# Demand-issued input tiles, look-ahead statistics, eight gate banks, two last rows added by GpSimd, and idle matmuls at the start

## The edit

Six things are changed.

- All input tiles are loaded by SyncE's queue, each when its buffer is free; before, the first eight were in GpSimd's queue, between the pieces of Wq. The first four pieces of Wq wait until half of tile 0 has landed, and the second unit of Wq waits for four normalised tiles.
- VectorE takes the statistics of tile i+1 before it normalises tile i, and ScalarE takes a tile's square root before it copies out the transpose of the tile before it. The sigmoid and logarithm of `beta` move from the start to behind the sixteenth group of q.
- TensorE runs 130 small matmuls (128x128x128, the identity with itself, result unused) before the first transpose, and 24 after each of the first two transposes.
- The gate projection uses eight PSUM banks from its ninth group on, where it had four.
- In the last chunk ScalarE takes the statistics of the first two rows, where it took three; the third row's go to VectorE.
- Of those two rows, x2 is read back from `y` into SBUF, GpSimd adds it in four pieces per row, and SyncE stores them. Before, they were added by an accumulating DMA.

```diff
 X3_LATE = (3, 7)
+def g_bank(i):
+    return i % 4 if i < 8 else (i - 4) % 8
 def gu_group(off):
...
 LAST = 2 * NCH - 1
-FIRST_SCALE = ((2, 3), (3, 1), (4, 2))
+FIRST_SCALE = ((2, 1), (3, 2))
 FFN_FREE = [12, 16, 28, 32, 64, 64]
...
     mn = mm_reg[:, 1024:2048].rearrange("p (j t) -> p j t", j=2)
-    terms = big2[:][:, 0:2 * D].bitcast(F32)
+    first_x2 = big2[:][:, 0:4 * D].bitcast(F32).rearrange("p (k t) -> p k t", k=2)
+    terms = big2[:][:, 4 * D:5 * D]
     hT = big2[:][:, 12 * D:16 * D].rearrange("p (i t) -> p i t", i=8)
...
     xin_in = [sem(f"xin{i}_in") for i in range(3)]
-    xin_first = [sem(f"xin{i}_first_in") for i in range(3)]
     xres_in = [sem(f"xres{i}_in") for i in range(3)]
...
     x3_in = [sem(f"x3_{i}_in") for i in range(2)]
+    first_in = [sem(f"first{i}_in") for i in range(2)]
+    first_out = [sem(f"first{i}_out") for i in range(2)]
     y_out = [sem(f"y{i}_out") for i in range(8)]
     def xin_slot(i):
-        return i % 3 if i < NT else i % 2
-    FIRST = 8
+        return i % 3 if i < NT else (i + 1) % 2
     def xin_sem(i):
-        return xin_first[xin_slot(i)] if i < FIRST else xin_in[xin_slot(i)]
+        return xin_in[xin_slot(i)]
     def xin_landed(i):
-        return 16 * sum(1 for k in range(0 if i < FIRST else FIRST, i + 1) if xin_slot(k) == xin_slot(i))
+        return 16 * sum(1 for k in range(i + 1) if xin_slot(k) == xin_slot(i))
     def xin_src(i):
...
     def sync_program(s):
+        s.dma_start(out=xin[0][:, 0], in_=xin_src(0)[:, 0]).then_inc(sem("xin_half_in"), 16)
+        s.dma_start(out=xin[0][:, 1], in_=xin_src(0)[:, 1]).then_inc(xin_sem(0), 16)
+        s.dma_start(out=xin[1], in_=xin_src(1)).then_inc(xin_sem(1), 16)
         s.dma_start(out=lam_bc[:], in_=bass.AP(beta_d.tensor, beta_d.offset, [[0, 128], [1, NH]])).then_inc(
...
         s.dma_start(out=lnb[:], in_=lnb_d).then_inc(sem("lnb_in"), 16)
-        for i in range(FIRST, 2 * NT):
-            s.wait_ge(sem("xn_ready"), NT if i in (16, 17) else i - 2 if i < NT else i - 1)
+        s.dma_start(out=xin[2], in_=xin_src(2)).then_inc(xin_sem(2), 16)
+        for i in range(3, 2 * NT):
+            s.wait_ge(sem("xn_ready"), i - 2 if i <= NT else i - 1)
             s.dma_start(out=xin[xin_slot(i)], in_=xin_src(i)).then_inc(xin_sem(i), 16)
...
             s.dma_start(out=fm[:, tl, :, :].rearrange("p h q -> p (h q)"), in_=s_x3[tl]).then_inc(x3_in[tl // 4], 16)
+        for b in range(4):
+            s.wait_ge(x2_out[b], X2_ALL[b])
+        s.wait_ge(sem("f_full"), 64 * LAST + 32)
+        for k in range(2):
+            s.dma_start(out=first_x2[:, k, :], in_=y_d[(8 + k) * 128:(9 + k) * 128, :]).then_inc(first_in[k], 16)
         s.wait_ge(x2_out[o_row(NT - 1)], x2_stored(NT - 1))
...
         s.dma_start(out=h_reg, in_=y_d[(NT - 1) * 128:NT * 128, :]).then_inc(sem("last_in"), 16)
+        for k in range(2):
+            s.wait_ge(sem("first_added"), 4 * (k + 1))
+            s.dma_start(out=y_d[(8 + k) * 128:(9 + k) * 128, :], in_=acc[:, k, :]).then_inc(first_out[k], 16)
         for n in range(4):
...
         for tl in range(8):
-            s.wait_ge(y_out[tl], 32 if tl < 7 else 16)
+            s.wait_ge(y_out[tl], 32 if 2 <= tl < 7 else 16)
+        s.wait_ge(first_out[0], 16)
+        s.wait_ge(first_out[1], 16)
         s.wait_ge(sem("last_out"), 64)
...
                             in_=src[:, q * PIECE:(q + 1) * PIECE]).then_inc(w_in[s][q], 16)
-        def load_x(i):
-            if i >= 3:
-                g.wait_ge(sem("xn_ready"), i - 2)
-            if i == 0:
-                g.dma_start(out=xin[0][:, 0], in_=xin_src(0)[:, 0]).then_inc(sem("xin_half_in"), 16)
-                g.dma_start(out=xin[0][:, 1], in_=xin_src(0)[:, 1]).then_inc(xin_sem(0), 16)
-                return
-            g.dma_start(out=xin[xin_slot(i)], in_=xin_src(i)).then_inc(xin_sem(i), 16)
         def load_head(hl):
...
                         in_=wq_d[0][:, hl * PIECE:(hl + 1) * PIECE]).then_inc(w_in[0][hl], 16)
-        load_x(0)
-        load_x(1)
         iota_f = two[:, 0, 0:128]
...
                allow_small_or_imprecise_dtypes=True).then_inc(sem("iota_ready"), 1)
-        load_x(2)
-        load_head(0)
-        load_head(1)
-        load_x(3)
-        load_head(2)
-        load_x(4)
-        load_head(3)
-        load_x(5)
-        load_x(6)
-        load_x(7)
+        g.wait_ge(sem("xin_half_in"), 16)
+        for hl in range(4):
+            load_head(hl)
         for u in range(1, 16):
-            if u == 2:
+            if u == 1:
+                g.wait_ge(sem("xn_ready"), 4)
+            elif u == 2:
                 g.wait_ge(sem("xn_ready"), 12)
...
             load_unit(attn_slot(u), (wq_d, wv_d, wg_d, wo_d)[u // 4][u % 4])
+        def add_row(half, tl, ready):
+            g.wait_ge(sem("y_ready"), ready)
+            n = 8 * half + tl
+            g.dma_start(out=y_d[n * 128:(n + 1) * 128, :], in_=acc[:, tl, :],
+                        accum_op=ALU.add).then_inc(y_out[tl], 16)
+        def add_here(k, pieces):
+            for n in pieces:
+                cols = slice(512 * n, 512 * (n + 1))
+                g.tensor_tensor(acc[:, k, cols], acc[:, k, cols], first_x2[:, k, cols],
+                                ALU.add).then_inc(sem("first_added"), 1)
         def add_rows(half):
...
                 g.wait_ge(x2_out[b], X2_ALL[b])
-            for tl in range(8 if half == 0 else 7):
-                n = 8 * half + tl
-                g.wait_ge(sem("y_ready"), n + 1)
-                g.dma_start(out=y_d[n * 128:(n + 1) * 128, :], in_=acc[:, tl, :],
-                            accum_op=ALU.add).then_inc(y_out[tl], 16)
+            for tl in range(8):
+                add_row(half, tl, 8 * half + tl + 1)
         for f in range(2 * NCH * 6):
...
             load_unit(ffn_slot(f), (fg_d if r in (0, 2) else fu_d if r in (1, 3) else fd_d)[b])
-        add_rows(1)
+        g.wait_ge(sem("y_ready"), 9)
+        g.wait_ge(first_in[0], 16)
+        add_here(0, range(4))
+        add_row(1, 2, 10)
+        g.wait_ge(sem("y_ready"), 11)
+        g.wait_ge(first_in[1], 16)
+        add_here(1, (0, 1))
+        add_row(1, 3, 12)
+        add_here(1, (2, 3))
+        for tl in range(4, 7):
+            add_row(1, tl, 8 + tl + 1)
     def vector_program(v):
...
         v.tensor_single_scalar(ident[:], two[:, 0, 0:128], c_zero[:, 0:1], ALU.is_equal).then_inc(sem("ident_ready"), 1)
-        v.wait_ge(sem("lam_ln"), 1)
-        v.tensor_scalar_max(loglam[:], loglam[:], c_n87[:, 0:1]).then_inc(sem("lam_clamped"), 1)
-        for i in range(2 * NT):
+        def x_stats(i):
             row = xin[xin_slot(i)]
-            par = lns[0] % 2
-            def landed(n):
+            for n in range(4):
                 if i == 0 and n == 0:
...
                     v.wait_ge(xin_sem(i), xin_landed(i))
-            stats([row[:, n // 2, n % 2, :] for n in range(4)], landed)
+                done(v.bn_stats(stats6[i % 2][:, 6 * n:6 * n + 6], row[:, n // 2, n % 2, :]))
+            aggregate()
+        def x_norm(i):
+            v.wait_ge(sem("sd_ready"), i + 1)
+            done(v.reciprocal(rstd[i % 2][:], sd[i % 2][:]))
+            settle()
+            v.wait_ge(sem("mv_ready"), i + 1)
             if i < NT:
...
                 v.wait_ge(sem("xb_mm"), i - NT - 1)
-            v.tensor_scalar(xn[xn_slot(i)], row, mv[par][:, 0:1], rstd[par][:],
+            v.tensor_scalar(xn[xn_slot(i)], xin[xin_slot(i)], mv[i % 2][:, 0:1], rstd[i % 2][:],
                             ALU.subtract, ALU.mult).then_inc(sem("xn_ready"), 1)
+        x_stats(0)
+        for i in range(2 * NT):
+            if 1 <= i < 2 * NT - 1:
+                x_stats(i + 1)
+            x_norm(i)
+            if i == 0:
+                x_stats(1)
+            if i == NT + 1:
+                v.wait_ge(sem("lam_ln"), 1)
+                v.tensor_scalar_max(loglam[:], loglam[:], c_n87[:, 0:1]).then_inc(sem("lam_clamped"), 1)
         v.wait_ge(sem("xn_ready"), 2 * NT)
...
                         first_scale(FIRST_SCALE.index((tl, n)))
-                    if c == NCH - 1 and not (ch == LAST and tl < 3):
+                    if c == NCH - 1 and not (ch == LAST and tl < 2):
                         v.wait_ge(sem("acc_done"), d + 1)
                         done(v.bn_stats(stats6[lns[0] % 2][:, 6 * n:6 * n + 6], dst))
-                        if n == 0 and tl >= (4 if ch == LAST else 1):
+                        if n == 0 and tl >= (3 if ch == LAST else 1):
                             last_scale(8 * half + tl - 1)
-                if c == NCH - 1 and not (ch == LAST and tl < 3):
+                if c == NCH - 1 and not (ch == LAST and tl < 2):
                     aggregate()
...
             a.activation(sd[par][:], mv[par][:, 1:2], AF.Sqrt, bias=c_eps[:, 0:1]).then_inc(sem("sd_ready"), 1)
-        a.wait_ge(sem("beta_in"), 16)
-        done(a.activation(lam_bc[:], lam_bc[:], AF.Sigmoid))
-        settle()
```

(79 more changed lines are left out.)

## What the kernel has to compute

```python
# x: (4, 4096, 2048) f32; Wq, Wv, Wg, Wo: 2048 x 2048; w_gate, w_up: 2048 x 8192; w_down: 8192 x 2048
x = x + layernorm(attn(layernorm(x)))
x = x + layernorm(ffn(layernorm(x)))

def attn(x):                       # 16 heads of 128
    q, v = x @ Wq, x @ Wv
    state[t] = sigmoid(beta) * state[t - 1] + v[t]      # per head, along the sequence
    y = layernorm(q * state) * ln_g + ln_b
    return (y * silu(x @ Wg)) @ Wo

def ffn(x):
    h = silu(x @ w_gate) * (x @ w_up)
    h = keep_2_largest_abs_of_every_4(h)
    return h @ w_down
```

## Where the time went without the edit

| what | us |
|---|---|
| median of 3 runs | 3671.93 |
| lowest, highest | 3667.84, 4140.45 |
| the profiled execution's own time | 3669.66 |
| its span in the trace, slowest core (core 5) | 3668.1 |
| spans of the eight cores | 3652.2 to 3668.1 |
| TensorE matmuls busy | 3598.4 (98%) |
| VectorE busy | 1776.2 (48%) |
| ScalarE busy | 571.1 (16%) |
| GpSimd busy | 256.2 (7%) |

### One profiled run, no edit

The page is one execution under the profiler, slowest core; times in us unless marked ns, Lnnn a source line. Parts: engine busy times, 40 slices in busy tenths (PEclk is TensorE's granted clock), DMA queues, the critical chain, the costliest instruction groups (busy, mean ns, idle before and its releaser), DMA issues.

```text
span 3668.1 us, 45292 instructions; the slowest of 8 cores (3652.2 to 3668.1 us)
## 1 busy us (share of the span) xinstructions
PE 3598.4 (98%) x17808; PEld 1672.5 (46%) x17808; DVE 1776.2 (48%) x2268; ACT 571.1 (16%) x769; POOL 256.2 (7%) x478
## 2 busy tenths in 40 slices
PE   6999999999999999999999999999999999999997
PEld 5444444444444444444444444444444444444443
DVE  5356978647644435343444435543433434343435
ACT  3311121123310101101010101201010101101013
POOL 1000000000000000000000000100000000000000
PEclk8999999999999999999999999999999999999998
DMA  8563131366754544525454536935455535535345
GB/s 205 127 174 47 24 47 24 47 140 178 206 95 71 92 65 74 92 46 92 69 84 78 91 60 134 163 59 92 63 85 83 84 62 85 83 56 92 57 82 103
DMA packets 81103, 331.16 MB, mean 90 GB/s; under 512 B 9216, under 2 KB 9216, under 8 KB 71424
## 3 DMA queue, kind: packets, MB, share of 16 engines
q0 software_dynamic: 68224, 259.03, 43.9%
q1 hardware_dynamic: 12672, 69.24, 5.8%
HBM read 525.36 MB, written 37.75 MB: 154 GB/s over the span
## 4 chain that ended last, share of the span: by engine, by line
PE 94%; DMA 2%; DVE 2%; ACT 1%; issue 1%; POOL 0%; DVEq 0%; ACTq 0%; SPq 0%; POOLq 0%
PE ps L1071 48%; PE ps L1085 23%; PE ps L887 11%; PE ps L1030 5%; PE ps L898 5%; DMA big<-x 1%; PE ps L923 1%; PE ps L872 1%; DMA ring<-Wq 0%; DVE w L543 0%; DMA w<-x 0%; DVE stats L425 0%; DVE big L653 0%; DVE big L566 0%; ACT big L711 0%
## 5 line engine op out<-in xcount | busy, mean ns | idle before, releaser
L1071 PE MATMUL ps<-big,ring 128*128 128x512 bf16 x6016 | 1304.7, 379 | 0.0
L1071 PEld LDWEIGHTS ps<-big,ring 128*128 128x128 bf16 x6016 | 588.6, 98 | 709.9
L1085 PE MATMUL ps<-ring,big 128*128 128x512 bf16 x3072 | 706.1, 379 | 0.0
L615 DVE TENSOR_TENSOR big<-ps,work 128x512 f32<-128x512 f32 x256 | 177.1, 692 | 1011.6 <-PE ps L1071 1009.7
L1085 PEld LDWEIGHTS ps<-ring,big 128*128 128x128 bf16 x3072 | 300.6, 98 | 362.5
L887 PE MATMUL ps<-big,ring 128*128 128x512 bf16 x2048 | 443.2, 379 | 1.9 <-ACT work L774 1.9
L653 DVE TENSOR_TENSOR big<-big,ps 128x512 f32<-128x512 f32 x448 | 296.3, 683 | 272.7 <-PE ps L1085 272.7
L1071 PE MATMUL ps<-big,w 128*128 128x512 bf16 x1920 | 419.3, 379 | 0.0
L831 ACT ACTIVATE work<-ps 128x512 f32<-128x512 f32 x256 | 142.2, 598 | 1361.9 <-PE ps L1071 1033.1
L887 PEld LDWEIGHTS ps<-big,ring 128*128 128x128 bf16 x2048 | 199.9, 98 | 243.6 <-issue 3.8
L1071 PEld LDWEIGHTS ps<-big,w 128*128 128x128 bf16 x1920 | 187.9, 98 | 226.5
(11 more groups left out here) (123 smaller groups left out, 1821.6 us busy)
## 6 DMA issues: line engine op xcount, KB each, us to landing
ring<-w_gate POOLq DMA_DIRECT2D x124, 512.0 KB, 12.5
ring<-w_down POOLq DMA_DIRECT2D x96, 512.0 KB, 12.4
ring<-w_up POOLq DMA_DIRECT2D x64, 512.0 KB, 16.9
w<-w_up POOLq DMA_DIRECT2D x60, 512.0 KB, 18.7
big<-x SPq DMA_DIRECT2D x19, 1024.0 KB, 9.1
w<-xprev SPq DMA_DIRECT2D x16, 1024.0 KB, 6.5
y<-big SPq DMA_DIRECT2D x16, 1024.0 KB, 5.6
w<-w_down POOLq DMA_DIRECT2D x32, 512.0 KB, 12.9
```

Source lines behind the costliest of these rows:

```text
L615: v.tensor_tensor(h_f[:, j, :], ps[:, ffn_bank(k0 + 4 + j), :], quad[:, j, :], ALU.mult).then_inc(sem("h_ready"), 1)
L1071: ins = p.matmul(ps[:, ffn_bank(k), :], w[:, kc, j, :], fm[:, 4 * tb:4 * tb + 4, kc, :], start=(kc == 0), stop=(kc == KC - 1))
L1085: ins = p.matmul(ps[:, ffn_bank(k), :], hT[:, i, 128 * tl:128 * (tl + 1)], w[:, i % 4, 512 * n:512 * (n + 1)], start=(i == 0), stop=(i == 7))
```

## Forecast, written ahead of the run

The prediction took TensorE as the bound, busy 3598 of 3668 us. Start 18, gate 2 and end about 5 made 25 of 3672 us: 3647 us, range 3634 to 3661.

## On the chip

Run time went up by 0.94%.

The changed kernel is slower than the kernel before: the ratio of the times is 1.0094, with a 95% interval of 1.005 to 1.0137. Its undisturbed executions took 3706.15 and 3702.41 us, against 3667.84 and 3671.93 us before (in other executions one die ran at a lower clock; they are left out of every ratio and median given here). The profiled execution took 3706.15 us, with a span of 3704.6 us on its slowest core and 3693.1 us or more on every core.

A forecast was written before the change was run, and what follows sets the result against it.

The forecast's parts named there:

- the change can win only in the first 125 us and behind the last matmul: Whole kernel: gains only there, where TensorE's 70 idle us lie, and in the first stage's clock; the body stays untouched.
- give back 7 us: Start: of 7.8 us of TensorE's waits for normalised tiles, nearly all one wait for tile 8, 7 us come back.
- 4 more near 110 us and between tiles: Start: a further wait near 110 us and gaps of a few tenths between tiles give 4 us.
- the whole start was to give 18: Start: the sum of the gains from tile waits, transposes' copies and the clock, 18 us.
- The 7 us wait for the ninth tile: Start: TensorE's wait for tile 8, landed only at 69.3 us behind Wq's second unit; its vanishing also saves 2 by the clock.
- the waits for the transposes' copies: Start: 7.3 us of waits shrink to about 4, as idle matmuls only fill them; gain 1 to 3 us.
- the idle matmuls save about 4 us by the clock: First stage: about 10 us were lost at a slow clock; idle matmuls fit into the 14 us wait and save about 4.
- the gate's wait of 1.9 us goes: Gate projection: the one wait of 1.9 us goes, a gain of 2 us.
- the end gives 5 us: End: two rows become plain stores of half the cost, the first accumulation starts some 4 us later; saved about 5.
- The strongest way to the other side: Start and end: later Wq pieces, slow idle matmuls, and GpSimd's adds delaying five accumulations by 10 us: 3682 us, outside the range.
- the later pieces of Wq eat the start's gain: Start, part of the slower case of 3682 us: later Wq pieces, with slow idle matmuls, eat the gain there.

## Review

### Why the prediction was wrong

**Main cause.** The changed kernel takes 1.0094 of the time before because VectorE takes the statistics of a tile ahead of the normalisation of the tile before it (the look-ahead). With it taken out of the changed kernel, the time falls to 0.9961 of the time before, so the rest of the change, taken together, gains; put alone into the kernel before, it raises the time to 1.0136, by 50 us. The 16 tiles of the earlier half make up the larger part: with look-ahead in the own tiles only, the kernel is at 0.9997, so they cost 0.0097 of the time (1.0094 less 0.9997) or 36 us, and the own tiles 0.0036 or 13 us (TensorE's waits for normalised own tiles are 16.2 us in the changed kernel and 6.4 without look-ahead).

**The mechanism.** A buffer comes free when its tile is normalised. Taking the statistics of tile i+1 ahead of the normalisation of tile i means that tile i cannot be normalised, nor its buffer be given back, until tile i+1 has landed. Two buffers with look-ahead work like one without: the load goes out at the end of a step, lands 4.9 us later (the median of the 16 loads), the statistics take 2.5 us, and the normalisation and small steps 2 us. This is the step of 9.5 us that the timeline shows, against 7.6 us of TensorE's work for it. That the landing and not the order of instructions is what matters was shown with the look-ahead in place and 14 of these loads left out: 0.9994, and no wait at the mean over the tiles of the earlier half. Besides, a delay of a load now reaches TensorE: its three longest waits in the stretch, 5.49, 8.87 and 3.08 us of 29.4, follow three loads that landed late. The Trainium skill, in Perfetto Trace Analysis, section Optimization Strategy, says that the same gap repeating for a stretch, on the engine that should be saturated, can mean too little buffer space for the next tile. The trace agrees: TensorE waits 10 times for one of these tiles, 29.4 us in all, and six of these waits are between 1.7 and 2.2 us long. The Trainium skill, in Trainium Kernel Development and Optimization, section Best Practices, advises double-buffering to overlap DMA with compute: two buffers were there before and after, and the loads overlapped in one order and not in the other, so the count alone didn't decide here.

**The clock on top.** Between the first mean and the V projection TensorE waits 29.5 us and is busy 8.5 us longer for the same work. Behind a wait of 5.49 us two groups took 9.67 us at a mean granted clock of 0.72, that is at 1.2 GHz for part of it, and 7.07 us at a granted clock of 1.00, 2.4 GHz, where no such wait preceded. These 38 us are the loss in this stretch.

**The steps of the prediction.** It forecast 3647 us, 25 less than before.

- That the change can win only in the first 125 us and behind the last matmul, and does not touch the body. This is the step that failed: the body lost 38 us, in which TensorE waited for tiles and ran at a lower clock behind the waits. The loop over the tiles runs on to 290 us for the tiles of the earlier half, and their normalisation was not looked at. TensorE had no wait there before, so nothing in its profile pointed at it; a change of order acts also where nothing was waiting.
- That the statistics a tile ahead, the square root before the copy and the earlier second unit of Wq give back 7 us, and 4 more near 110 us and between tiles. The look-ahead was counted as a gain, and its price in buffers was left out. Even in the own tiles it loses 13 us. Without it, the other parts bring the start of the V projection forward by 4.6 us (294.3 to 289.7), where the whole start was to give 18. The 7 us wait for the ninth tile is indeed gone there (its transposes start at 70.4 us without a wait, at 74.6 before), but the one near 110 us stays (3.99 us, 3.71 before), and so do the waits for the transposes' copies (7.1 us, 7.3 before), which were to shrink to about 4. The wait for the first piece of Wq is 10.4 us there, 3.2 before: the prediction had priced its late issue at nothing and named it only as a risk.
- That the idle matmuls save about 4 us by the clock. With and without them the kernel without look-ahead took 0.9961 and 0.9960 (the intervals leave room for a few us either way), and at 44 us the two traces are 0.3 us apart. The clock they raise is gone again by 24.7 us, when the first piece of Wq lands (sixteen matmuls in 1.86 us), and comes up by 30.58 us also without them.
- That the gate's wait of 1.9 us goes. It did: the V and gate projections together take 453.9 us and not 455.8.
- That the end gives 5 us. Right in direction, and mis-sized: from the first down-projection to the end the changed kernel gains 9.3 us. The last four stores are through 10.7 us after their issue, not 20.2. The first accumulating DMA did go out later, 23.3 us ahead of the last matmul's start and not 26.5, behind 4.96 us of GpSimd's adds, but with five added rows in place of seven the time from there to the end is 42.0 us and not 54.3. A plain store of a row landed 7.6 us after its issue, an added row 11.5 us (medians of two and five).
- The strongest way to the other side was sought in GpSimd's adds and slow idle matmuls. Neither cost much: in the changed kernel the idle matmuls were through before the first tile, and the end got shorter. The third part of it, that the later pieces of Wq eat the start's gain, did come in part, with the wait of 10.4 to 11.0 us. The slower result came by a way that was not named.

**The late issue of Wq.** Holding back the first four pieces of Wq looked like the next thing to undo, as TensorE waits 10.4 us for one. Issued at once, they made the kernel about 6 us slower (0.9978 against 0.9961): the third tile's statistics began at 31.84 us and not at 20.18. TensorE's longest wait there, 8.84 us, is for a copy that ScalarE does only behind the square root of that third tile, another look-ahead of the change, which was left in place. The Trainium skill says, in DMA: Bandwidth & Descriptors, section Issuing engines are not separate DMA queues, that transfers issued by different engines run on the same 16 DMA engines and interleave; the trace agrees, since pieces in GpSimd's queue delayed tiles in SyncE's by 11.7 us.

What stays open: whether issuing Wq at once would pay with ScalarE's copy ahead of the square root was not tried, whether a third buffer for the tiles of the earlier half would make the look-ahead pay was not tried either, and the share of the 4.6 us at the start that each remaining part brings was not measured apart.

### What to carry to other kernels

Before work on tile i+1 is put ahead of the last use of tile i, count the buffers: the look-ahead takes one away from prefetching, and with two left it exposes the whole landing of a load in each step. Compare the new step (landing, statistics, normalisation) with the consumer's period, in every loop that the function serves and not only in the stretch that has waits today. And undo a wait only after seeing whom it protects: an input held back may be what lets a more urgent one land.

### What the runs showed of the hardware

A wait of TensorE can cost more than its length. After 5.49 us of idle time the next 32 matmuls of 512 columns took 9.67 us in place of 7.07, and after 8.87 us 8.64. Of seven waits between 1.7 and 3.1 us in the same stretch, two (1.98 and 2.06 us) were followed by 8.75 us for the same work and five by 7.07. GpSimd's adds of two f32 tiles of 128x512 took 1.24 us each (4.96 us for four), and while they ran two of VectorE's 128x1 operations took 0.55 and 0.88 us that otherwise take 0.16; others beside them kept their time.
